# New order of four engines' lists in the second attention and last FFN of a two-layer transformer kernel

## The edit

The order of the calls from the middle of the second attention to the end; no call is added or dropped, and no function changes.

```diff
--- before.py
+++ after.py
@@ -1176,50 +1176,54 @@
             values(2)
             project(8)
             outputs(0)
-            for n in range(6, 8):
-                turn_heads(n)
-                project(n + 3)
+            turn_heads(6)
+            project(9)
+            turn_heads(7)
+            project(10)
+            turn_heads(8)
+            outputs(1)
+            out1(0)
             scores(4)
-            outputs(1)
-            for n in range(2):
-                turn_heads(n + 8)
-                out1(n)
             scores(5)
             outputs(2)
+            turn_heads(9)
+            out1(1)
             scores(6)
+            outputs(3)
+            out1(2)
+            out1(3)
             turn_heads(10)
-            for n in range(2, 4):
-                outputs(n + 1)
-                out1(n)
+            outputs(4)
             scores(7)
             outputs(5)
             out1(4)
             turn1(0)
+            out1(5)
             outputs(6)
-            out1(5)
+            for n in range(0, 3):
+                up1(n)
             out1(6)
-            up1(0)
             outputs(7)
-            up1(1)
-            up1(2)
+            for n in range(3, 6):
+                up1(n)
             out1(7)
-            for n in range(3, 8):
-                up1(n)
-            for n in PAIR_BANKS:
-                pair_bias(n)
+            up1(6)
+            pair_bias(2)
+            down1(0, 0, 2)
+            down1(0, 2, 4)
+            pair_bias(3)
+            up1(7)
             e.wait_ge(sT_done, NU)
             down_bias(1)
             turn1(1)
-            down1(0, 0, 2)
-            down1(0, 2, 4)
-            for n in range(4):
+            down1(0, 4, 6)
+            for n in range(0, 8):
                 up1_last(n)
-            down1(0, 4, 6)
-            for n in range(4, 8):
-                up1_last(n)
+            down1(1, 0, 2)
             down1(0, 6, 8)
-            for n in range(NPAIR):
-                down1(1, 2 * n, 2 * n + 2)
+            down1(1, 2, 4)
+            down1(1, 4, 6)
+            down1(1, 6, 8)
 
         @block.scalar
         def _(e):
@@ -1484,30 +1488,35 @@
             move_x(1)
             move_heads(5)
             exps(1)
-            exps(2)
             move_outputs(0)
             move_heads(6)
+            move_heads(7)
+            exps(2)
+            exps(3)
             move_values(2)
-            move_heads(7)
-            for n in range(1, 3):
-                exps(n + 2)
-                move_heads(n + 7)
-                move_outputs(n)
+            move_outputs(1)
+            move_heads(8)
+            move_outputs(2)
+            move_heads(9)
+            exps(4)
             move_outputs(3)
             exps(5)
+            move_heads(10)
             exps(6)
             move_outputs(4)
-            move_heads(10)
             move_outputs(5)
             split_high(e, 1, 0)
             exps(7)
-            for n in range(2):
-                move_outputs(n + 6)
+            move_outputs(6)
+            for n in range(0, 3):
                 gelus(n)
-            for n in range(2, 8):
+            move_outputs(7)
+            for n in range(3, 6):
                 gelus(n)
             split_high(e, 1, 1)
-            for n in range(NPAIR):
+            gelus(6)
+            gelus(7)
+            for n in range(0, 4):
                 gelu_pair(n)
 
         @block.vector
@@ -1833,42 +1842,43 @@
             denominators(0)
             rope(6)
             denominators(1)
-            for n in range(2):
-                turn_back(n)
-                rope(n + 7)
+            turn_back(0)
+            rope(7)
+            turn_back(1)
+            rope(8)
+            turn_max(3)
+            rope(9)
             denominators(2)
-            turn_max(3)
+            denominators(3)
             turn_back(2)
-            rope(9)
             turn_max(4)
-            denominators(3)
+            turn_max(5)
+            turn_back(3)
             rope(10)
             denominators(4)
-            turn_max(5)
-            turn_back(3)
+            turn_max(6)
             turn_back(4)
-            turn_max(6)
             denominators(5)
+            after_out1(0)
+            turn_back(5)
             denominators(6)
-            turn_back(5)
-            after_out1(0)
+            ln_norm(e, 3, 0)
             turn_max(7)
-            ln_norm(e, 3, 0)
+            minus_max(e, dve, 7)
             turn_back(6)
-            minus_max(e, dve, 7)
             split_low(e, 1, 0)
             denominators(7)
             turn_back(7)
             ternary(6)
             ternary(7)
             split_pair(e, 0, 0)
+            split_pair(e, 0, 1)
             after_out1(1)
-            split_pair(e, 0, 1)
             ln_norm(e, 3, 1)
             split_pair(e, 0, 2)
             split_low(e, 1, 1)
             split_pair(e, 0, 3)
-            for n in range(NPAIR):
+            for n in range(0, 4):
                 split_pair(e, 1, n)
             after_down1(0)
             after_down1(1)
@@ -1981,20 +1991,21 @@
             normalise(e, pool, 1)
             minus_max(e, pool, 2)
             rotate(7)
+            rotate(8)
+            minus_max(e, pool, 3)
             normalise(e, pool, 2)
-            for n in range(3, 5):
-                rotate(n + 5)
-                minus_max(e, pool, n)
+            rotate(9)
             normalise(e, pool, 3)
+            minus_max(e, pool, 4)
+            minus_max(e, pool, 5)
+            normalise(e, pool, 4)
             rotate(10)
-            normalise(e, pool, 4)
-            minus_max(e, pool, 5)
             minus_max(e, pool, 6)
             normalise(e, pool, 5)
+            ln_pow(e, 3, 0)
+            add_bias(0)
             normalise(e, pool, 6)
-            ln_pow(e, 3, 0)
             normalise(e, pool, 7)
-            add_bias(0)
             ln_pow(e, 3, 1)
```

## The computation

```python
x = x + _L0_attn_ref(_layernorm(x), ...)      # 16 heads of 16, all keys
x = x + _L0_ffn_ref(_layernorm(x), ...)       # ternary weights, 704 wide
x = x + _L1_attn_ref(_layernorm(x), ...)      # 32 query heads, 8 key heads of 64
x = x + _L1_ffn_ref(_layernorm(x), ...)       # ternary weights, 1024 wide

# _L1_attn_ref: rotary q and k, window of 32 keys back, causal
scores = einsum('bhqd,bhkd->bhqk', q, k) * scale
scores = where(masked, -inf, scores)
out = einsum('bhqk,bhkd->bhqd', softmax(scores), v)
return out.reshape(B, S, H * D) @ wo.T

# _L1_ffn_ref
h = gelu(x @ w1_q.T + b1)
return h @ w2_q.T + b2
```

## Baseline

| | before |
|---|---|
| median time of 3 runs | 190.1 us |
| profiled execution: its time | 189.86 us |
| its span (slowest core; cores 186.7 to 188.1) | 188.1 us |
| busy TensorE, VectorE, ScalarE, GpSimd | 175.5, 151.9, 101.6, 111.5 us |
| chain that ended last: GpSimd, VectorE, TensorE, issue | 28%, 25%, 25%, 6% |
| granted TensorE clock, all cores | 0.998 to 1.000 |

### Its profile

The page is one execution under the profiler, slowest core; times in us unless marked ns, Lnnn a source line. Parts: engine busy times, 40 slices in busy tenths (PEclk is TensorE's granted clock), DMA queues, the critical chain, the costliest instruction groups (busy, mean ns, idle before and its releaser), DMA issues.

```text
span 188.1 us, 4521 instructions; the slowest of 8 cores (186.7 to 188.1 us)
## 1 busy us (share of the span) xinstructions
PE 175.5 (93%) x1697; PEld 105.4 (56%) x1697; DVE 151.9 (81%) x324; ACT 101.6 (54%) x234; POOL 111.5 (59%) x122
## 2 busy tenths in 40 slices
PE   7989977999999998999999999999999897999994
PEld 2447732454545544445555554765555676888772
DVE  6599879978797876579788898639999999887674
ACT  2147764579899769868484824333305322434440
POOL 6388410099999999960543629987376774613200
DMA  4829999999400000000000000221000220000001
GB/s 108 223 53 256 263 280 331 321 299 336 149 0 3 2 0 3 0 0 3 0 3 0 5 0 0 52 44 21 17 0 10 48 47 2 0 3 0 0 0 56
DMA packets 13684, 13.83 MB, mean 74 GB/s; under 512 B 5632, under 2 KB 12000, under 8 KB 13408
## 3 DMA queue, kind: packets, MB, share of 16 engines
q1 hardware_dynamic: 12960, 13.03, 24.9%
q10 hardware_dynamic: 704, 0.52, 1.1%
HBM read 12.24 MB, written 0.26 MB: 66 GB/s over the span
## 4 chain that ended last, share of the span: by engine, by line
POOL 28%; DVE 25%; PE 25%; issue 6%; ACT 1%; POOLq 0%; DVEq 0%; ACTq 0%
POOL work L1917 6%; POOL t L1915 6%; POOL t L1919 5%; PE psum L822 4%; PE psum L789 3%; PE psum L938 3%; PE psum L757 3%; DVE mneg L1520 3%; PE psum L744 2%; DVE area L1675 2%; DVE area L1673 2%; DVE mneg L1596 2%; DVE area L1653 2%; POOL area L1924 2%; PE psum L698 2%
## 5 line engine op out<-in xcount | busy, mean ns | idle before, releaser
L1304 ACT ACTIVATE area<-psum 128x320 f32<-128x320 f32 (+1 forms) x96 | 42.2, 496 | 9.9 <-PE psum L744 8.5
L1596 DVE TENSOR_REDUCE mneg<-psum 128x1 f16<-128x1024 f32 x31 | 37.1, 1220 | 9.5 <-PE psum L698 9.5
L744 PE MATMUL psum<-area 128*128 128x320 f16 (+1 forms) x96 | 27.7, 330 | 0.7 <-ACT area L1304 0.4
L757 PE MATMUL psum<-area 128*32 128x160 f32 (+1 forms) x512 | 22.3, 292 | 0.1
L698 PE MATMUL psum<-area 128*128 128x512 f16 x62 | 18.5, 381 | 0.2 <-DVE mneg L1520 0.2
L1915 POOL TENSOR_SCALAR t<-area,thr 128x1408 f16<-128x1408 f32 (+2 forms) x4 | 12.1, 3034 | 10.2 <-DVE thr L1531 10.1
L757 PEld LDWEIGHTS psum<-area 128*32 128x32 f32 x512 | 12.7, 109 | 9.2 <-issue 5.9
L744 PEld LDWEIGHTS psum<-area 128*128 128x128 f16 x96 | 9.0, 97 | 15.6 <-ACT area L1304 8.2
L1932 POOL TENSOR_TENSOR area<-area 128x512 f32<-128x512 f32 (+1 forms) x11 | 13.9, 1268 | 6.2 <-DVE area L1653 5.0
L938 PE MATMUL psum<-wo_s,area 128*128 128x256 f32 x64 | 15.1, 381 | 0.2 <-ACT area L1349 0.2
L515 POOL TENSOR_TENSOR area<-area 128x512 f32<-128x512 f32 x8 | 8.4, 1048 | 11.6 <-DVE area L1689 11.6
(11 more groups left out here) (154 smaller groups left out, 412.8 us busy)
## 6 DMA issues: line engine op xcount, KB each, us to landing
wq_s<-wq SPq DMA_DIRECT2D x1, 2048.0 KB, 12.2
area<-f1w SPq DMA_DIRECT2D x2, 1024.0 KB, 19.5
wo_s<-wo SPq DMA_DIRECT2D x1, 2048.0 KB, 23.6
area<-w SPq DMA_DIRECT2D x2, 704.0 KB, 8.3
area<-x_in SPq DMA_DIRECT2D x4, 256.0 KB, 7.5
area<-vals SPq DMA_DIRECT2D x32, 32.0 KB, 1.9
area<-w SPq DMA_DIRECT2D x1, 640.0 KB, 10.8
wk_s<-wk SPq DMA_DIRECT2D x1, 512.0 KB, 8.2
```

The source lines that it names most:

```text
L744: MM(bank(score_bank(step, part))[:, 0:heads * group_size(step)], KT[:, j, kt * P:(kt + 1) * P], q, start=True, stop=True).then_inc(st_rea ...
L757: last = MM(psum[QD * h:QD * h + QD, 7, 0:n], V0[:, kt, GJ[r][1], :], prob0[:, step % PR, h * n:(h + 1) * n], start=(kt == 0), stop=(kt == ...
L1304: act.activation(prob0[:, step % PR, part * n:(part + 1) * n], bank(score_bank(step, part))[:, 0:n], ACT.Exp, scale=float(D0) ** -0.5).the ...
L1596: dve.tensor_reduce(mneg[:, which:which + 1], psum[:, b:b + 2, :], AX.XY, ALU.max, negate=True).then_inc(max_done, 1)
```

## Forecast, written ahead of the run

VectorE and TensorE, both nearly full, were taken as the bound. A later scores(7) (+0.4 us) and two more up-projections (+0.4) raised 190.1 to 190.9 us, less perhaps 0.1 at the tail: 190.8 us, range 187.8 to 193.2.

## On the chip

Change in run time: +0.2%.

The changed kernel takes 190.39 us (median of 11 runs) against 190.08 us before (11 runs); the ratio is 1.002, 95% interval 1.0011 to 1.0030. So it is slower by 0.3 us, clear of the noise, and the same within 2%. The prediction was 190.8 us in a range from 187.8 to 193.2.

A forecast was written before the change was run, and what follows sets the result against it.

The forecast's parts named there:

- VectorE and TensorE are nearly full: Where the change acts, VectorE is busy 9.64 us of 10 and TensorE 9.28, then 9.60; no work is removed.
- the 0.7 us of VectorE's idle time: Idle time a new order can fill on VectorE, such as the exp wait before the last denominators: about 0.7 us.
- the forecast's own sum: For the whole kernel, 190.1 + 0.8 = 190.9 us, less perhaps 0.1 at the tail: 190.8 us.
- the combines wait on GpSimd: VectorE's 64x16 combines, 0.17 us elsewhere, are stretched beside a GpSimd addition; one took 1.05 us.
- 2.4 us of it to win: Stretched combines on VectorE up to 163 us, counted at about 2.4 us, that a new order could win.
- about 1 us of new waits to pay: New orders also bring collisions with GpSimd, of about 1 us by the old count.
- scores(4) behind outputs(1) and out1(0) makes turn_max(4) wait 0.4 us: On TensorE, scores(4) now stands behind those two calls, so turn_max(4) waits about 0.4 us.
- after_out1(0) waits 0.7 us: It waits about 0.7 us for out1(3), since out1(2) and out1(3) now run back to back.
- scores(7) ends 0.4 us later: Scores(7) ends near 165.1 us instead of 164.7, before any collision with GpSimd: +0.4 us.
- the stretch from there to the end of the last out1 grows from 11.6 to 12.05 us: TensorE, almost gapless there, gets two more up-projections of 0.22 us each ahead of outputs(7): +0.4 us.
- the tail wins 0.1 us at most: Behind out1(7) calls follow as before and down1's early pieces win nothing; perhaps 0.1 us less at the tail.

The follow-up runs named there:

- The attention's order alone: The changed call order only up to turn1(0), the order before from there on, against the kernel before: ratio 1.0142, 193.29 us.
- the tail's order alone: The order before up to turn1(0), the changed TensorE, ScalarE and VectorE lists from there on, against the kernel before: ratio 0.9992.

## Review

### Why the prediction was right, and where it was right for other reasons

The main cause of the outcome: in the new order VectorE's combines (64x16 operations on two SBUF tiles) wait 1.28 us longer for GpSimd's operations that run beside them (3.16 us against 1.88), and that is more than the 0.66 us by which the new order shortens VectorE's list otherwise. It leaves 0.62 us at the last `turn_back`; the tail then gives back 0.19. The sum is 0.43 us in the traces and 0.31 us in the times (190.39 against 190.08). With GpSimd's last three rotary additions replaced by the writing of a constant, which reads nothing, the two orders end within 0.04 us of each other.

Along the chain that ended last it adds up like this: `turn_back(6)`, where VectorE hands over to TensorE, comes 1.68 us later (1.28 of held combines and 0.61 of `minus_max(7)`, which now stands ahead of it, less 0.16 of idle time, add up to 1.73). TensorE's way from there to the last residual of the attention is 1.07 us shorter, since `out1(5)` now runs ahead of `outputs(6)`. The second norm's power gives back 0.18 us.

- **That VectorE and TensorE are nearly full and that only idle time and waits can be won**: right. VectorE's list set when TensorE could go on: moving two calls in GpSimd's list alone, `rotate(9)` and `rotate(10)` ahead of a normalisation each, took 0.77 us of waiting off VectorE's combines, and the end came 0.74 us earlier. Of the 0.7 us of VectorE's idle time that a new order might fill, 0.52 were filled; the forecast's own sum had no term for it.
- **That the combines wait on GpSimd, with 2.4 us of it to win and about 1 us of new waits to pay**: the mechanism was right, the balance had the wrong sign. From the first `turn_back` to the last the waits rose from 1.88 to 3.16 us (the 2.4 counted one combine ahead of it too, which did not change). I had looked at the list of GpSimd only for lateness. In it `rotate(9)` and `rotate(10)` stand directly behind a normalisation. At `rotate(9)` GpSimd then reads for 2.3 us without a gap, and two neighbouring combines are held, 0.41 and 1.05 us; at `rotate(10)` one is held 0.89 us.
- **That scores(4) behind outputs(1) and out1(0) makes turn_max(4) wait 0.4 us, and that after_out1(0) waits 0.7 us**: this step fails. Neither wait is in the trace, and with the constant in place of the rotary additions they do not appear either. VectorE's idle time fell from 1.88 to 1.36 us. The schedule by hand had these calls of TensorE too late; which of its terms made it so I have not traced.
- **That scores(7) ends 0.4 us later, and that the stretch from there to the end of the last out1 grows from 11.6 to 12.05 us**: both wrong, in opposite directions. `scores(7)` ended 1.3 us earlier, at 163.36 against 164.68 us, and the stretch took 13.5 us (to 176.85), since `outputs(5)` found no input and waited 1.21 us for VectorE. TensorE's list was not the limit there but VectorE's, up to `turn_back(6)`, so summing TensorE's calls could not give the end. When the tail's order was changed alone, two extra up-projections and `out1(5)` ahead of `outputs(6)` together cost 0.24 us, not 0.45.
- **That the tail wins 0.1 us at most**: near. It wins 0.18 us behind the second tile's residual, not through `down1`, but because `split_pair(0, 1)` no longer runs on VectorE beside GpSimd's power, which takes 0.57 us instead of 0.75.
- What the prediction lacked is how the parts hang together. The attention's order alone costs 1.7 us at the end, the tail's order alone 0.06, both together 0.43. The tail's order puts `out1(5)` ahead of `outputs(6)`, and that fills a wait of 1.85 us that the attention's order makes; this one swap gives 0.78 us back. The held combines are the larger part of that wait, so the forecast's tail and its collisions were never two separate terms.

So +0.8 us was forecast and +0.3 came. That the number was near is in part luck: new waits and a later `scores(7)` were forecast that did not come, 1.28 us of held combines came that were not in the sum, and the errors partly cancelled. The Trainium skill states the rule behind the main cause (SBUF — State Buffer, section "Who interferes with whom"): a VectorE instruction with two SBUF inputs contends with a GpSimd instruction that reads SBUF, and not with one that only writes. The traces here agree: a combine took 0.17 us beside a constant being written, and up to 1.22 us beside an addition.

### What to carry to other kernels

When lists are reordered on engines that are all nearly full, write down beside VectorE's list which of its operations read two SBUF tiles, and see which GpSimd reads will run beside them: here that moved 1.28 us, twice what the order itself won. Look for GpSimd operations back to back: here `normalise(2)` with `rotate(9)` behind it held two neighbouring combines for 1.46 us together, one releasing VectorE only for its next short operation to meet the other; with the rotation moved ahead they held one combine each, 0.99 us together. What a meeting costs is what is left of the GpSimd operation when the combine starts. And test the parts of a reordering together as well as alone: the pieces here cost 1.7 and 0.06 us alone and 0.43 together.

### What the runs showed of the hardware

A combine of 64x16 elements, 0.17 us alone, is held for as long as the 128x512 addition, subtraction or multiplication on GpSimd that it meets still runs, up to 1.05 us more, and ends 0.02 to 0.05 us after it. On core 1 of the eight kernels, from 130 to 176 us, this was so for all 44 combines that met one (0.24 to 1.22 us), and the 191 that met nothing took 0.17 us, as did the 5 that met the writing of a constant. VectorE's reductions (0.63 to 0.69 us beside such an operation, 0.64 to 0.69 alone) and its transposes out of PSUM (0.65 to 0.72 and 0.70 to 0.71) kept their durations. Such waits stand in the profile as busy time of VectorE, not as idle time. It goes the other way too: GpSimd's power of 128x1 took 0.75 us beside a half-split on VectorE and 0.57 us without. Not expected was how exactly this adds up: over 32 us and 8 kernels, the stretch from the first to the last `turn_back`, less its held combines, is one of two numbers, 29.57 or 30.21 us, to 0.02.
